# Moving the writes of filtered rows to ScalarE's DMA queue in a low-pass convolution kernel

### What does this kernel compute?

```python
# x: (16, 64, 64, 768) float32; Dh = 192
xs = jnp.einsum('bhwc,dc->bhwd', x, W1) + b1
xs = jax.nn.gelu(xs, approximate=False)
xs = fft_low(xs)     # fft2 over h and w, keep the 32 x 32 middle frequencies, ifft2, real part, abs
xs = jnp.einsum('bhwd,cd->bhwc', xs, W2) + b2
return x + xs
```

### Which lines change?

The writes of `rows` move from SyncE to ScalarE, and there are two for a pair of tiles, each of 96 KB in pieces of 256 bytes, in place of four of 48 KB. `rows` has another order of its axes, with the pair first; a part of `cols` is read back by two DMAs with runs of 1536 bytes, in place of one with 24 KB for each partition. The constant matrix `fh` has its rows in the order that fits. The subtraction that makes `y_lo` stands in the next double step, behind its first hid tile, in place of the end of the one in which ScalarE makes `y_hi`.

```diff
-SPLIT_AT = {1: 0, 2: 1, 3: 2, 5: 3}
+HI_AT = {1: 0, 2: 1, 3: 2, 5: 3}
+LO_AT = {2: 0, 3: 1, 4: 2, 6: 3}
...
-    rows = nc.dram_tensor("rows", (H, 2, MCOLS, BLOCKS, 2, DB), F32, kind="Internal").ap()
+    rows = nc.dram_tensor("rows", (PAIRS, 2 * 2 * MCOLS, 2, BLOCKS, 2, DB), F32, kind="Internal").ap()
...
-            def write_rows(i, q):
-                sp.wait_ge(s_fs, PAIRS * i + q + 1)
-                for t in range(2):
-                    for v in range(2):
-                        sp.dma_start(rows[4 * q + 2 * t:4 * q + 2 * t + 2, :, :, :, v, :].rearrange("a u m j n -> (a u m) j n"),
-                                     filt[v:P:2, q % 2, t, :].rearrange("p (j n) -> p j n", j=BLOCKS)).then_inc(s_fw[q % 2], 16)
-
             def read_cols(i, c):
                 for n in range(2):
-                    sp.wait_ge(s_fw[n], 64 * (PAIRS // 2 * i + 2 * (c + 1)))
+                    sp.wait_ge(s_fw[n], 32 * (PAIRS // 2 * i + 2 * (c + 1)))
                 if later(i):
                     sp.wait_ge(s_ylast, i)
-                sp.dma_start(cols[c:P:HGROUPS, :, :, :].rearrange("p m j n -> p (m j n)"),
-                             rows[ROWS_PER * c:ROWS_PER * (c + 1)].rearrange("h u m j v n -> (h u) (m j v n)")).then_inc(s_cols[c], 16)
+                for t in range(2):
+                    sp.dma_start(cols[2 * c + t:P:8, :, :, :].rearrange("p m j n -> p m (j n)"),
+                                 rows[4 * c:4 * c + 4, :, t, :, :, :].rearrange("q (x m) j v n -> (q x) m (j v n)", m=MCOLS)).then_inc(s_cols[c], 16)
...
+            def write_rows(i, q):
+                act.wait_ge(s_fs, PAIRS * i + q + 1)
+                for v in range(2):
+                    act.dma_start(rows[q, :, :, :, v, :].rearrange("p t j n -> p (t j) n"),
+                                  filt[v:P:2, q % 2, :, :].rearrange("p t (j n) -> p (t j) n", j=BLOCKS)).then_inc(s_fw[q % 2], 16)
...
# ScalarE, one double step (p = 2 + 2 * d)
                     if (x := pair_at(i, p, a, n)) is not None:
                         gelu_pair(*x)
+                    if (f := pair_at(i, p - 1, a, n)) is not None:
+                        write_rows(*f)
                     for m in range(2):
                         if (x := pair_at(i, p + 2 + m, a, n)) is not None:
                             xhi_pair(*x)
...
                     if (x := pair_at(i, p + 1, a, n)) is not None:
                         gelu_pair(*x)
+                    if (f := pair_at(i, p, a, n)) is not None:
+                        write_rows(*f)
                     if c and d < FIRST_O:
                         for b in range(BANKS_PER):
                             y_bank(i - 1, BANKS_PER * d + b)
-                    if c and d in SPLIT_AT:
-                        split_hi(i - 1, SPLIT_AT[d])
+                    if c and d in HI_AT:
+                        split_hi(i - 1, HI_AT[d])
...
# VectorE, one double step
                     if here[0] is not None:
                         hid_tile(here[0][0], 2 * here[0][1])
+                    if c and d in LO_AT:
+                        split_lo(i - 1, LO_AT[d])
+                    if here[0] is not None:
                         hid_tile(here[0][0], 2 * here[0][1] + 1)
                         hid_lo_pair(*here[0])
...
                     if units:
                         add_unit(i - 1, units[2])
-                    if c and d in SPLIT_AT:
-                        split_lo(i - 1, SPLIT_AT[d])
```

More of the change, by code:

```diff
@@ L211, in head @@
                 load_x(0, 5)
-                write_rows(0, 0)
             def turn(i, a, c, n):
@@ L226, in turn @@
                             load_xo(i - 1, u)
-                    if (f := pair_at(i, p - 1, a, n)) is not None:
-                        write_rows(*f)
                     if a and d == DSTEPS - 1:
                         read_cols(i, HGROUPS - 1)
-                    if (f := pair_at(i, p, a, n)) is not None:
-                        write_rows(*f)
                 if c:
@@ L280, in y_bank @@
                     for n in range(HGROUPS):
-                        pe.wait_ge(s_cols[n], 16 * (i + 1))
+                        pe.wait_ge(s_cols[n], 32 * (i + 1))
                     pe.wait_ge(s_corner, i + 1)
@@ L371, in stage_filtered @@
                 if q >= 2 or later(i):
-                    act.wait_ge(s_fw[q % 2], 64 * (PAIRS // 2 * i + q // 2))
+                    act.wait_ge(s_fw[q % 2], 32 * (PAIRS // 2 * i + q // 2))
                 if q % 4 == 0 and later(i):
-                    act.wait_ge(s_cols[q // 4], 16 * i)
+                    act.wait_ge(s_cols[q // 4], 32 * i)
                 nc.scalar.activation(filt[:, q % 2, :, :].rearrange("p t d -> p (t d)"), ps_f[:, 0:2 * D], ACT.Copy).then_inc(s_fs, 1)
+            def write_rows(i, q):
[3 more added lines that the diff above has]
+                                  filt[v:P:2, q % 2, :, :].rearrange("p t (j n) -> p (t j) n", j=BLOCKS)).then_inc(s_fw[q % 2], 16)
             def y_bank(i, b):
@@ L404, in head @@
                 stage_filtered(0, 0)
+                write_rows(0, 0)
                 xhi_pair(0, 3)
@@ L574, in filters @@
     filter_w = np.kron(np.eye(2), real)
-    filter_h = np.einsum("uv,hg->uhgv", np.eye(2), real).reshape(2, HGROUPS, ROWS_PER, P)
-    filter_h = filter_h.transpose(2, 0, 1, 3).reshape(P, P)
+    filter_h = np.einsum("uv,hg->uhgv", np.eye(2), real).reshape(2, HGROUPS, 4, 2, 2, P)
+    filter_h = filter_h.transpose(2, 4, 0, 1, 3, 5).reshape(P, P)
     corner_in = np.zeros((2, W, 4))
```

### What does the profiler show before the change?

The page is one execution under the profiler, slowest core; times in us unless marked ns, Lnnn a source line. Parts: engine busy times, 40 slices in busy tenths (PEclk is TensorE's granted clock), DMA queues, the critical chain, the costliest instruction groups (busy, mean ns, idle before and its releaser), DMA issues.

```text
span 2199.8 us, 44769 instructions
## 1 busy us (share of the span) xinstructions
PE 2109.0 (96%) x15584; PEld 1887.3 (86%) x15584; DVE 1559.6 (71%) x2054; ACT 907.3 (41%) x1284; POOL 368.0 (17%) x500
## 2 busy tenths in 40 slices
PE   7899999999999999999999999999999999999988
PEld 6898888888889898888988889888898888889876
DVE  6867587676867767677686776868767686766835
ACT  5553443435334344343544335353343533535320
POOL 2311111112111121111211112111111111112100
PEclk9999999999999999999999999999999999999999
DMA  7889899898998989989899999999989899898979
GB/s 234 254 298 344 303 337 332 298 356 317 338 312 312 367 300 339 343 291 355 306 343 318 347 334 317 348 318 337 329 292 359 297 348 318 300 351 307 325 280 363
DMA packets 365629, 707.64 MB, mean 322 GB/s; under 512 B 230800, under 2 KB 231952, under 8 KB 363536
## 3 DMA queue, kind: packets, MB, share of 16 engines
q1 hardware_dynamic: 365584, 707.04, 90.7%
HBM read 455.25 MB, written 251.66 MB: 321 GB/s over the span
## 4 chain that ended last, share of the span: by engine, by line
PE 57%; SPq 19%; DMA 11%; issue 6%; DVE 4%; ACT 3%; ACTq 0%; DVEq 0%
PE ps_o L309 20%; PE ps_h L257 16%; SPq L185 12%; DMA rows<-filt 10%; PE ps_o L291 8%; PE ps_h L258 7%; SPq L175 3%; PE ps_o L289 2%; SPq L179 2%; PE ps_f L268 2%; DVE xo L481 1%; PE ps_f L270 1%; PE ps_f L269 1%; DVE xlo L441 1%; ACT y_hi L394 1%
## 5 line engine op out<-in xcount | busy, mean ns | idle before, releaser
L257 PE MATMUL ps_h<-w1s,xhi 128*128 128x384 f32 x3072 | 913.7, 365 | 33.7 <-DVE xlo L441 17.6
L258 PE MATMUL ps_h<-w1s,xlo 128*128 128x192 f32 x3072 | 773.0, 252 | 0.0
L257 PEld LDWEIGHTS ps_h<-w1s,xhi 128*128 128x128 f32 x3072 | 579.5, 189 | 73.6 <-issue 48.5
L258 PEld LDWEIGHTS ps_h<-w1s,xlo 128*128 128x128 f32 x3072 | 589.3, 192 | 0.0
L481 DVE SCALAR_TENSOR_TENSOR xo<-ps_o,b_cols,xo 128x1024 f32<-128x1024 f32 x384 | 491.0, 1281 | 129.0 <-PE ps_o L309 121.6
L376 ACT ACTIVATE filt<-ps_f 128x384 f32<-128x384 f32 x256 | 123.3, 482 | 1001.6 <-PE ps_f L270 614.5
L441 DVE TENSOR_TENSOR xlo<-xin,xhi 128x1536 fp32r<-128x1536 f32 x256 | 467.9, 1828 | 24.0 <-ACT xhi L358 23.6
L553 POOL TENSOR_TENSOR diff<-hid 128x192 f32<-128x192 f32 x240 | 204.6, 852 | 1317.4 <-ACT hid L367 1315.4
L358 ACT ACTIVATE xhi<-xin 128x1536 fp32r<-128x1536 f32 x256 | 377.4, 1482 | 79.4 <-PE ps_h L258 71.5
L309 PE MATMUL ps_o<-y_hi,w_hi 64*128 64x512 f32 x2304 | 347.9, 408 | 6.0 <-DVE xo L481 3.4
L309 PE MATMUL ps_o<-y_hi,w_lo 64*128 64x512 f32 x2304 | 333.5, 395 | 0.0
(11 more groups left out here) (33 smaller groups left out, 1065.5 us busy)
## 6 DMA issues: line engine op xcount, KB each, us to landing
xin<-xt_dram SPq DMA_DIRECT2D x256, 768.0 KB, 6.6
xo<-xr_dram SPq DMA_DIRECT2D x384, 512.0 KB, 10.4
out_dram<-xo SPq DMA_DIRECT2D x384, 512.0 KB, 9.1
rows<-filt SPq DMA_DIRECT2D x1024, 48.0 KB, 5.6
cols<-rows SPq DMA_DIRECT2D x64, 768.0 KB, 4.6
xo<-w2t_dram SPq DMA_DIRECT2D x2, 576.0 KB, 10.9
xo<-w1t_dram SPq DMA_DIRECT2D x1, 576.0 KB, 4.5
xo<-corner_out_dram SPq DMA_DIRECT2D x1, 256.0 KB, 7.6
```

The costliest lines, as they stand in the source:

```text
L257: nc.tensor.matmul(ps_h[tt][:, 0:2 * D], hi, w1s[:, k, :], start=k == 0, stop=False)
L258: ins = nc.tensor.matmul(ps_h[tt][:, D:2 * D], lo, w1s[:, k, 0:D], start=False, stop=k == KC - 1)
```

### How fast was the old version?

| | before |
|---|---|
| Time, median of 3 (lowest to highest) | 2199.22 us (2198.2 to 2208.65) |
| Profiled execution: its time, its span | 2202.18 us, 2199.8 us |
| TensorE matmul busy | 2109.0 us (96%) |
| VectorE busy | 1559.6 us (71%) |
| ScalarE busy | 907.3 us (41%) |
| GpSimd busy | 368.0 us (17%) |
| DMA queue q1, share of 16 engines | 90.7% |
| Moved by DMA | 707.64 MB in 365629 packets |
| Packets under 512 bytes | 230800 |
| Mean granted TensorE clock | 0.984 |

### What happened to the run time?

The edit saved 2.8% of the run time.

| | before | after |
|---|---|---|
| Time, median of 4 runs each (lowest to highest) | 2198.71 us (2189.41 to 2208.65) | 2137.11 us (2135.39 to 2138.05) |
| Ratio, 95% interval | | 0.9722 [0.9691, 0.9753] |
| Span of the profiled execution | 2199.8 us | 2132.9 us |
| TensorE matmul busy | 2109.0 us | 2082.8 us |
| Span less TensorE busy | 90.8 us | 50.1 us |

What follows compares the result with a forecast made beforehand. The prediction took TensorE to bound the kernel almost everywhere. Its sum was 2199 - 40 (filter matmul waits) - 12 (late y_lo) + 38 (ScalarE's issues) = 2185 us, with a range of 2150 to 2232 us.

Steps and rivals of the forecast that it cites:

- the wait before the filter matmul would go: TensorE's filter matmul waits 40.1 us in 15 waits; most should go, entered as 40 us saved.
- the writes would no longer stand behind large transfers: Row writes leave the shared queue, so they no longer stand behind transfers of 512 and 768 KB.
- the late `y_lo`: The later y_lo subtraction no longer holds up the next hid tile, saving perhaps 0.8 us an image, 12 us in all.
- issues would hold ScalarE up in the y steps: Two write issues ahead of the y banks cost TensorE 22 to 64 us in all, 38 us in the sum.
- The 0.7 to 2 us a step: TensorE's loss in each of an image's two y steps from two issues ahead of the banks.
- the 0.7 us of the `xhi` wait: Part of ScalarE's issue time in a y step that its wait for xhi absorbs, 0.7 us.
- the 1.2 us that ScalarE has in hand: In y steps, TensorE wants bank four about 1.2 us after bank zero is out, when ScalarE may compute it.
- An issue was priced by its pieces: Issue on ScalarE: 640 ns for 48 KB, estimated 0.65 to 1.0 us for twice the pieces, 1.3 to 2.0 us a pair.
- no cure for waits could bring more than 91 us: Whole kernel: TensorE is busy 2109.0 of 2199.8 us, so curing waits can gain at most 91 us.

### Why the prediction named the right side and the wrong size

The forecast was 2185 us in a range of 2150 to 2232 us; the change brought 2137.11 us, below the range.

**The main cause.** Before, SyncE issued everything. A pair of rows that ScalarE had staged waited there behind stores and loads, and its issues took long, eight of them up to 12.07 us. ScalarE could not stage again until they had landed, and in nearly every image TensorE stood still before the filter matmul: 40.1 us in 15 waits, 0.9 us after the change. With the writes put back on SyncE and all the rest of the change kept, the kernel took 2188.5 us and the wait was 38.0 us; with them on ScalarE and only the `y_lo` move undone it took 2148.5 us (before, on the same chip, 2203.9 us). So with the rest of the change in place, who issues the writes is worth about 51 us (2188.5 against 2137.1 us, on two chips). It pays only because there are two: with four writes on ScalarE the kernel took 2326.9 us in the old layout and 2353.9 us in the new one, slower than before by 5.8% and 6.1%. That ScalarE must be the one to issue them is not shown: no other engine's queue was tried.

**Right: the wait before the filter matmul would go.** The 40 us in the sum came to 39.2 us (40.1 less 0.9).

**Right only in part: the reason, that the writes would no longer stand behind large transfers.** They had stood behind loads and stores, but in SyncE's program, ahead of their issue: a staged pair waited 1.7 us in the median and up to 8.9 us for its first issue, and 0.3 us and at most 1.3 us after the change. Once issued they were no faster: the same 48 KB writes took 5.6 us to land from SyncE and 6.0 us from ScalarE. The Trainium skill says in "DMA: Bandwidth & Descriptors", section "Issuing engines are not separate DMA queues", that DMAs of all issuing engines run on the same 16 DMA engines, and that another issuer saves only the sequencer's time, which is usually small beside the DMA itself. The trace agrees on the landing; the time saved was not small here, since it had set a pause of TensorE in nearly every image.

**Right: the late `y_lo`.** The 12 us in the sum came to 12.5 us in TensorE's wait for `hid` (16.1 to 3.6 us). Undoing it in the changed kernel cost 11.4 us (2148.5 against 2137.1 us, on two chips). By itself in the kernel before, though, it brought 33.6 us (2203.9 to 2170.3 us): the pauses before the filter matmul became shorter too (29.8 us) and less half clock came with them. Why they became shorter is open, so the gain cannot be split into one share for each part.

**The step that failed: issues would hold ScalarE up in the y steps for 22 to 64 us of TensorE's time, 38 us in the sum.** It was 4.5 us. The 0.7 to 2 us a step come out only if the issues of both pairs of a y step are counted in full (2.6 to 4.0 us), less the 0.7 us of the `xhi` wait and the 1.2 us that ScalarE has in hand. Two of these estimates were too high. An issue was priced by its pieces, up to 1.0 us for twice as many; it took 611 ns, as one of half the size had (640 ns). And an issue does not cost ScalarE its full length: the trace shows two of them running beside the two GELU activations ahead of them, so that 0.49 us of 1.18 us is left. Before, ScalarE took the first bank of a y step 2.5 us after TensorE had begun it; after the change it was mostly 4.2 to 4.6 us in the first y step of an image and 3.4 us in the second. TensorE could bear some 1.5 us of this delay; it waited up to 0.6 us in the first and not at all in the second. The mechanism itself is real: with four writes ScalarE idled 1.7 us before the banks and TensorE waited 74.0 us for them. With 4.5 us in place of 38 the prediction's own sum gives 2151.5 us, just inside the range.

**The term that was missing: the clock.** TensorE's busy time fell by 26.2 us for the same matmuls (mean granted clock 0.984 before, 0.997 after), and 20.7 us of this in the 14 turns in which the clock no longer halved behind a pause. This took the time below the range. A pause of about 3 us put into the changed kernel once a turn brought the half clock back behind each of its 14 pauses and 24.7 us of busy time in those turns (29.2 us in all); pauses of 0.74 us brought none. The Trainium skill describes it in "TensorE: Matmul & The Clock Gate", section "HAM oscillation — how this bites in real kernels", where waits for DMA let the clock fall again and again; the trace agrees in 10 of 14 images, where the pause hung on the landing of the row writes. The statement that no cure for waits could bring more than 91 us left the clock out in the same way.

Put together from the profiles: 39.2 + 12.5 + 26.2 us won, less 4.5 us for ScalarE in the y steps and 4.3 us of longer waits for `xlo` in the first 104 us (21.9 against 17.6 us), is 69.1 us; the spans differ by 66.9 us. The 2.2 us between them were not traced further.

### What carries over to other kernels?

When an engine waits for a DMA to land, look first at how long the data stood ready before the issue: a crowded issuing program can cost more than the transfer, and another queue will not make the transfer itself faster. An engine that computes can issue DMAs at little cost as long as they fit beside the instructions ahead of them; count issues rather than bytes, since here two a pair won 2.8% and four lost 6%. And add to the price of a TensorE pause what the granted clock does behind it, which here was about half of the pauses themselves (20.7 us for 39.2 us; 24.7 us for 42.6 us where they were put in).

### What did the runs show of the hardware?

- An issue took the same time for 192 pieces (48 KB, 632 ns on ScalarE's queue) as for 384 (96 KB, 611 ns).
- An activation and a DMA issue of ScalarE overlap, and the next activation waits for the last issue: 0.4 to 0.5 us before the banks of y behind two issues, 1.7 to 1.9 us behind four.
- On SyncE's crowded queue an issue of a row write took up to 2.9 us with 48 KB; on ScalarE's own queue at most 1.6 us with 96 KB.
- TensorE's pauses of 0.74 to 0.8 us had no half clock behind them; of those of 1.3 to 4.3 us before the change 10 of 14 had one, and all 14 of some 3.05 us that were put in. Length alone did not decide: before the change a pause of 3.06 us had none and one of 1.77 us had it.
- Reading `cols` back in runs of 1536 bytes in place of 24 KB a partition raised the packets from 365629 to 389180. On SyncE's queue, with all the change but the move, this stood beside 92.3% DMA share and 2188.5 us, where the late `y_lo` alone had 92.1% and 2170.3 us; how much of those 18.2 us is the runs and how much the larger writes was not measured.
